# Two chunks of lead instead of three in the first stage of a two-layer graph network, and a slot's stores ahead of a wait

## The chip, the cores and the metric

The kernel runs on one core of a Trainium2 chip. The metric is device time in microseconds of one execution. Before the change it is 3119.2 us (median of 3 runs, 3116.59 to 3124.67).

## The reference, cut to what matters

The network has 50,000 nodes with 128 features and 50,000 edges sorted by destination. Two layers follow each other: attention over the incoming edges, then messages with a learned mask.

```python
h = relu(layernorm(x))
# layer 0: attention
xt = (h @ W.T + bias).reshape(n, 4, 32)
alpha_src = sum(xt * a_src, -1); alpha_dst = sum(xt * a_dst, -1)
alpha = leaky_relu(alpha_src[src] + alpha_dst[dst], 0.2)
ex = exp(alpha - segment_max(alpha, dst)[dst])
alpha = ex / (segment_sum(ex, dst)[dst] + 1e-16)
x = x + segment_sum(xt[src] * alpha, dst)
# layer 1: messages
h = relu(layernorm(x))
hid = relu(h[src] @ W1[:128] + h[dst] @ W1[128:] + b1)
mask = sigmoid(hid @ W2 + b2)
w = mask / (segment_sum(mask, src)[src] + 1e-9)
agg = segment_sum(w * h[dst], src)
x = x + relu(where(deg > 0, 0.5 * h + 0.5 * agg, h) @ Wl + bl)
```

## The kernel before, in words

Four stages follow one another: `nodes_in` (the one that changes), `attention`, `messages` and `nodes_out`. Scratch tables in HBM carry data between them: `by_src` (projected node rows with their source scores), `by_dst` (for every edge, its destination's row and score), `node_pairs` (node rows, their norm and their first-layer product), `sums`.

`nodes_in` works in slots. Node chunks are 1280 rows (10 per partition); there are 39 and a tail of 80 rows. Edge chunks are 10 columns of 128 edges; there are 39 and a tail of 2 columns. Slot n holds node chunk n and edge chunk n - LAG. All buffers (`pair_rows`, `src_rows`, `dst_rows`) come five-fold (NB = 5).

What each engine does for slot n:

- SyncE (SP) loads x into `pair_rows` four slots ahead (L675, before it the waits for `src_stored` and `stored` of the buffer's last use, that is of slot n - 1), then stores `by_src` (L680) and `node_pairs` (L681) once `mul_kept` says that they are complete, and `by_dst` (L685) once `e_kept` does.
- GpSimd (POOL) gathers destination rows of x by edge into `dst_rows`, 10 indirect DMAs a chunk (L705), up to five chunks ahead; a chunk waits for `e_stored`, the landing of the `by_dst` store that last used its buffer. After all 40 chunks it waits for every `by_src` store and begins the picks of the attention stage (L282, called at L713).
- VectorE takes statistics two slots ahead, of the node rows first (L579, after `x_in`) and then of the edge rows (L804, after `e_in`). It then moves slot n's products out of PSUM in four groups, `keep` (L847, L853), and keeps the edge scores (L862, L866). After the statistics of the tail's slot it marks edge runs once (`marks`, L743).
- ScalarE normalizes (L922, L928) and copies transposes out of PSUM; TensorE transposes (L966, L974) and multiplies (L985, L986 for nodes, L995 for edges).

`lagged_chunks` (L141) writes the slots out in order: the first ten are unrolled, then a loop over turns of five slots, then the rest are unrolled. Each engine runs its body in that order; there is no planner.

Of the kernel before, what the change touches and what calls it, by code (L numbers as in the profile page):

```python
# [28 lines left out]
D = 128  # L29
# [39 lines left out]
def wait_past(eng, sem, value):  # L69

    if isinstance(value, int) and value <= 0:
        return
    eng.wait_ge(sem, value)  # L73


def wait_apart(eng, past, sem, value):


    wait_past(eng, sem, value)
    if not isinstance(value, int):  # L80
        eng.sem_inc(past, 1)
# [23 lines left out]
def uses(buf, buffers):  # L105

    return len(range(buf, NCHUNKS + 1, buffers))
# [17 lines left out]
        body(*(at(c + i) for i in range(lead + 1)))  # L125


LAG = 3


class Slot:
# [9 lines left out]
def lagged_chunks(eng, body, lead):  # L141

    def chunk(c):
        if not 0 <= c <= NCHUNKS:
            return None
        if c < NCHUNKS:
            return Chunk(c, c % NB, c // NB)
        return Chunk(c, c % NB, c // NB, parts=TAIL, tiles=1)  # L150

    def at(n):
        if not 0 <= n <= NCHUNKS + LAG:
            return None
        return Slot(n, n % NB, chunk(n), chunk(n - LAG))

    def inside(k, i):
        n = NB * k + i
        return Slot(n, i % NB, Chunk(n, i % NB, k + i // NB), Chunk(n - LAG, (i - LAG) % NB, k + (i - LAG) // NB))

    turns = (NCHUNKS - lead) // NB
    for n in range(-lead, 2 * NB):
        body(*(at(n + i) for i in range(lead + 1)))
    with eng.Fori(2, turns) as k:
        for h in range(NB):
            body(*(inside(k, h + i) for i in range(lead + 1)))
    for n in range(NB * turns, NCHUNKS + LAG + 1):
        body(*(at(n + i) for i in range(lead + 1)))
# [434 lines left out]
def nodes_in(nc, m, k, e, first, joint, x, by_src, by_dst, pairs, spent):  # L603
# [6 lines left out]
    pair_rows = [m.sb(f"pair_rows{i}", [P, NC, PAIR]) for i in range(NB)]  # L610
# [22 lines left out]
    x_in = m.sems("in_x_landed", NB)  # L633
    e_in = m.sems("in_edges_landed", NB)
    src_stored = m.sems("in_src_stored", NB)
    stored = m.sems("in_stored", NB)
# [13 lines left out]
    def columns(ch):  # L650

        return NC if ch.parts == P else T - NCHUNKS * NC
# [13 lines left out]
    with nc.Block(no_gpsimd_drain=True) as block:  # L666
        @block.sync
        def _(sp):
            def body(now, _1, _2, _3, coming):
                if coming and coming.node:  # L670
                    ch = coming.node

                    wait_apart(sp, k.sp_past, src_stored[ch.buf], 16 * ch.turn)
                    wait_apart(sp, k.sp_past, stored[ch.buf], 16 * ch.turn)
                    sp.dma_start(pair_rows[ch.buf][0:ch.parts, 0:ch.tiles, 0:D], ch.rows(x, slice(0, D))).then_inc(x_in[ch.buf], 16)  # L675
                if now and now.node:
                    ch = now.node
                    part = (slice(0, ch.parts), slice(0, ch.tiles))
                    wait_apart(sp, k.sp_past, mul_kept, ch.c * NGROUPS + ch.groups())
                    sp.dma_start(ch.rows(by_src, slice(0, XT)), src_rows[ch.buf][part]).then_inc(src_stored[ch.buf], 16)  # L680
                    sp.dma_start(ch.rows(pairs, slice(0, PAIR)), pair_rows[ch.buf][part]).then_inc(stored[ch.buf], 16)  # L681
                if now and now.edge:
                    ch = now.edge
                    wait_apart(sp, k.sp_past, e_kept, ch.c + 1)
                    sp.dma_start(by_dst[:, bass.ds(ch.c * NC, columns(ch)), :],  # L685
                                 dst_rows[ch.buf][:, 0:columns(ch), :]).then_inc(e_stored[ch.buf], 16)

            for sem in spent:
                sp.sem_clear(sem)
            lagged_chunks(sp, body, lead=4)  # L690
            for h in range(-(-EC // NC)):
                wait_apart(sp, k.sp_past, e_stored[h], 16)
            sp.dma_start(first.dst[0][:, :, :], by_dst[:, 0:EC, :]).then_inc(first.streamed[0], 16)
            for h in range(NB):
                wait_apart(sp, k.sp_past, stored[h], 16 * uses(h, NB))
                wait_apart(sp, k.sp_past, e_stored[h], 16 * uses(h, NB))
# [201 lines left out]
        def _(act):  # L898
            def turn(slot, g):
                node, edge = slot.node, slot.edge  # L900
                if node and g < node.groups():
                    p = node.parts
                    q, b, j, n = node.group(g)
                    act.wait_ge(turn_done, q + 1)
                    wait_past(act, mul_done, q - 1)
                    act.activation(turned[b][:, 0:n, 0:p], ps_t[b][:, 0:n * D].rearrange("p (j f) -> p j f", j=n)[:, :, 0:p],
                                   ACT.Copy).then_inc(turn_kept, 1)
                if edge and g < edge.groups():
                    q, b, _, _ = edge.group(g)
                    j, n = edge_group(edge, g)  # L910
                    act.wait_ge(e_turn_done, q + 1)
                    wait_past(act, e_mul_done, q - 1)
                    act.activation(e_turned[b][:, 0:n, :], ps_e[:, 0:n * D].rearrange("p (j f) -> p j f", j=n),
                                   ACT.Copy).then_inc(e_turn_kept, 1)
# [38 lines left out]
        def _(pe):  # L953
# [4 lines left out]
            def turn_over(slot, g):  # L958
                node, edge = slot.node, slot.edge
                if node and g < node.groups():  # L960
                    p = node.parts
                    q, b, j, n = node.group(g)
                    pe.wait_ge(norm_done, q + 1)
                    wait_past(pe, turn_kept, q - 1)
                    for i in range(n):
                        ins = pe.transpose(ps_t[b][:, i * D:i * D + p], src_rows[node.buf][0:p, j + i, 0:D], k.ident[0:p, 0:p])  # L966
                    ins.then_inc(turn_done, 1)
                if edge and g < edge.groups():
                    q, b, _, _ = edge.group(g)
                    j, n = edge_group(edge, g)  # L970
                    pe.wait_ge(e_norm_done, q + 1)
                    wait_past(pe, e_turn_kept, q)
                    for i in range(n):
                        ins = pe.transpose(ps_e[:, i * D:(i + 1) * D], centred[edge.buf][:, j + i, :], k.ident[:, :])  # L974
                    ins.then_inc(e_turn_done, 1)

            def multiply(slot, g):
                node, edge = slot.node, slot.edge
                if node and g < node.groups():
                    p = node.parts  # L980
                    q, b, j, n = node.group(g)
                    pe.wait_ge(turn_kept, q + 1)
                    wait_past(pe, mul_kept, q - 1)
                    for i in range(n):
                        pe.matmul(ps_a[b][0:p, i * XT:(i + 1) * XT], turned[b][:, i, 0:p], k.proj[:, 0:XT], start=True, stop=True)  # L985
                        ins = pe.matmul(ps_b[b][0:p, i * D:(i + 1) * D], turned[b][:, i, 0:p], k.w1_src[:, :], start=True, stop=True)  # L986
                    ins.then_inc(mul_done, 1)
                if edge and g < edge.groups():
                    q, b, _, _ = edge.group(g)
                    j, n = edge_group(edge, g)  # L990
                    pe.wait_ge(e_turn_kept, q + 1)
                    if g == 0:
                        wait_past(pe, e_read, edge.c)
                    for i in range(n):
                        ins = pe.matmul(ps_s[:, (j + i) * HEADS:(j + i + 1) * HEADS], e_turned[b][:, i, :],  # L995
                                        k.proj[:, XT:XT + HEADS], start=True, stop=True)
                    ins.then_inc(e_mul_done, 1)
# [970 lines left out]
```

## Time and profile before

| | us |
|---|---|
| median of 3 runs | 3119.2 |
| the profiled execution's own time | 3122.65 |
| its span, first to last instruction | 3120.9 |
| POOL busy | 2166.0 (69%) |
| VectorE busy | 1942.1 (62%) |
| TensorE busy | 1297.3 (42%) |
| ScalarE busy | 1195.2 (38%) |
| mean granted TensorE clock | 0.675 |

Spans are read from the program's first instruction. The first stage runs from about 11 to 580 us. A row of a timeline gives start, duration, engine, line, operation, output and inputs, how many alike instructions it merges, and in brackets the idle time before it with what ended it ("issue" is time in which the engine waited for nothing that the profile shows). A row of DMA issues gives the size and the median time from issue to landing.

### The profile page before, as it was taken

What the parts mean: (1) busy time and instruction counts of PE and PEld (TensorE: products, weight loads), DVE (VectorE), ACT (ScalarE), POOL (GpSimd) and SP (SyncE); (2) the same over time, 40 slices, a digit from 0 to 9 for tenths busy, and PEclk for the clock granted to TensorE, in tenths of its full rate; (3) what the DMA queues carried; (4) which work ended last, traced back from release to release, by engine and by line L of the source; (5) the groups of instructions that cost most, each with busy time, mean ns of one, the idle gap of its engine ahead of it and who ended that gap; (6) DMA issues with size and microseconds to landing.
All of it is one profiled execution on the core that took longest, in us unless ns stands there. A gap on an engine that the chain in (4) does not pass through costs nothing. (4 is left out here: it accounts for less than half of the span.)

```text
span 3120.9 us, 35990 instructions
## 1 busy us (share of the span) xinstructions
PE 1297.3 (42%) x8254; PEld 1190.2 (38%) x8254; DVE 1942.1 (62%) x5782; ACT 1195.2 (38%) x2708; POOL 2166.0 (69%) x1973
## 2 busy tenths in 40 slices
PE   5777777412122221222234343344334433430766
PEld 5777777412111211122234333233333323320655
DVE  7666667687777767676757454445444443530999
ACT  5766666434333433333322211121122112111887
POOL 6776667677777777777778888888888888874000
PEclk9888878556555655556566666666566656665999
DMA  7888887534434443444333333333334444424996
GB/s 231 312 287 283 287 279 276 179 132 163 137 131 134 166 132 130 131 142 147 107 95 60 62 61 62 63 61 61 62 61 73 80 81 79 81 35 92 294 335 211
DMA packets 332502, 452.00 MB, mean 145 GB/s; under 512 B 43206, under 2 KB 272128, under 8 KB 327390
## 3 DMA queue, kind: packets, MB, share of 16 engines
q1 hardware_dynamic: 216542, 312.63, 29.2%
q0 software_dynamic: 113088, 137.57, 21.9%
q10 hardware_dynamic: 2752, 0.60, 0.1%
q14 instruction: 93, 0.76, 0.1%
q8 instruction: 27, 0.44, 0.1%
HBM read 209.19 MB, written 261.01 MB: 151 GB/s over the span
## 5 line engine op out<-in xcount | busy, mean ns | idle before, releaser
L1518 POOL DMA_INDIRECT sums<-me_out,me_to x392 | 634.2, 1618 | 150.4 <-issue 110.3
L705 POOL DMA_INDIRECT dst_rows<-in_x_dram,in_dst_at x392 | 373.2, 952 | 171.2 <-issue 113.9
L1510 POOL DMA_INDIRECT me_prod<-node_pairs,me_at x392 | 389.8, 995 | 121.5 <-issue 118.5
L1114 POOL DMA_INDIRECT node_pairs<-at_out,put_at x392 | 388.1, 990 | 119.4 <-issue 119.1
L282 POOL DMA_INDIRECT at_src<-by_src,src_at x392 | 374.7, 956 | 134.8 <-issue 118.5
L1400 PE MATMUL at_ps_t<-ident,at_h 128*128 128x128 f32 x392 | 102.0, 404 | 758.8 <-ACT at_h L1373 666.4
L1400 PEld LDWEIGHTS at_ps_t<-ident,at_h 128*128 128x128 f32 x392 | 72.1, 212 | 775.1 <-ACT at_h L1373 774.7
L1726 PE MATMUL me_ps_q<-w_dst,me_turned 128*128 128x128 f32 x784 | 141.7, 345 | 362.6 <-DVE me_prod L1641 362.6
L1582 DVE SCALAR_TENSOR_TENSOR me_same<-me_ps_r,me_keys,upto 128x128 f32<-128x128 f32 x392 | 115.3, 348 | 270.3 <-PE me_ps_r L1702 270.3
L1726 PEld LDWEIGHTS me_ps_q<-w_dst,me_turned 128*128 128x128 f32 x784 | 130.6, 254 | 372.4 <-issue 367.2
L1737 PE MATMUL me_ps_v<-me_msg,me_same 128*128 128x130 f32 x784 | 172.2, 351 | 202.4 <-DVE me_msg L1654 202.4
L1737 PEld LDWEIGHTS me_ps_v<-me_msg,me_same 128*128 128x128 f32 x784 | 149.1, 261 | 210.5 <-issue 180.1
L1635 DVE TENSOR_TENSOR me_to<-me_to_f,me_spill 128x14 int32<-128x14 f32 x28 | 4.9, 174 | 328.1 <-DMA sums<-me_out,me_to 328.0
L1853 ACT ACTIVATE no_mixed<-no_x,no_small 128x128 f32<-128x128 f32 x391 | 165.7, 486 | 70.0 <-DVE no_small L1818 70.0
L1677 ACT ACTIVATE me_turned<-me_ps_t 128x512 f32<-128x512 f32 x112 | 60.9, 544 | 316.9 <-PE me_ps_t L1715 316.7
L985 PE MATMUL ps_a<-proj,turned 128*128 128x132 f32 (+1 forms) x782 | 178.5, 315 | 7.6 <-DVE pair_rows L853 5.3
L986 PE MATMUL ps_b<-w_src,turned 128*128 128x128 f32 (+1 forms) x782 | 172.0, 307 | 0.0
L1281 DVE TENSOR_TENSOR at_out<-at_ps_p,b 128x512 f32<-128x512 f32 x112 | 67.4, 623 | 165.3 <-PE at_ps_p L1410 165.3
L1683 ACT ACTIVATE me_held<-me_logit,b 128x14 f32<-128x14 f32 x28 | 7.7, 276 | 421.4 <-DVE me_logit L1648 421.4
L922 ACT ACTIVATE src_rows<-pair_rows,small 128x128 f32<-128x128 f32 x391 | 166.4, 488 | 0.5 <-DVE small L840 0.5
L1373 ACT ACTIVATE at_h<-at_out,at_small 128x128 f32<-128x128 f32 x392 | 153.8, 479 | 26.7 <-DVE at_small L1259 26.7
L1689 ACT ACTIVATE me_out<-me_ps_v 128x390 f32<-128x390 f32 (+1 forms) x140 | 66.5, 475 | 241.2 <-PE me_ps_v L1739 194.8
(258 smaller groups left out, 4567.5 us busy)
## 6 DMA issues: line engine op xcount, KB each, us to landing
node_pairs<-pair_rows SPq DMA_DIRECT2D x39, 1300.0 KB, 7.6
at_dst<-by_dst SPq DMA_DIRECT2D x28, 924.0 KB, 8.5
by_src<-src_rows SPq DMA_DIRECT2D x39, 660.0 KB, 4.7
by_dst<-dst_rows SPq DMA_DIRECT2D x39, 660.0 KB, 8.7
sums<-blank SPq DMA_DIRECT2D x28, 910.0 KB, 6.4
no_total<-sums SPq DMA_DIRECT2D x39, 650.0 KB, 7.1
h_rev<-at_h SPq DMA_DIRECT2D x28, 896.0 KB, 3.8
me_h<-h_rev SPq DMA_DIRECT2D x196, 128.0 KB, 2.1
```

The lines of the kernel that those rows point to most:

```text
L282: pool.indirect_dma_start(self.rows[b][:, j, :], None, by_src[:, :], bass.IndirectOffsetOnAxis(self.at[b][:, j:j + 1], 0)).then_inc(self.p ...
L705: pool.indirect_dma_start(dst_rows[coming.buf][:, j, 0:D], None, x[:, :], bass.IndirectOffsetOnAxis(dst_at[coming.buf][:, j:j + 1], 0)).th ...
L922: ins = act.activation(src_rows[node.buf][0:p, j, 0:D], pair_rows[node.buf][0:p, j, 0:D], ACT.Relu, bias=s[0:p, 7, j:j + 1], scale=s[0:p, ...
L985: pe.matmul(ps_a[b][0:p, i * XT:(i + 1) * XT], turned[b][:, i, 0:p], k.proj[:, 0:XT], start=True, stop=True)
L986: ins = pe.matmul(ps_b[b][0:p, i * D:(i + 1) * D], turned[b][:, i, 0:p], k.w1_src[:, :], start=True, stop=True)
L1114: pool.indirect_dma_start(pairs[:, :], bass.IndirectOffsetOnAxis(put_at[b][:, j:j + 1], 0), out_rows[b][:, j, :], None, bounds_check=N - 1 ...
L1400: ins = pe.transpose(ps_t[:, i * P:(i + 1) * P], h_rows[b][:, EC - 1 - (j + i), :], k.ident[:, :])
L1510: pool.indirect_dma_start(prod[b][:, j, :], None, halves[:, :], bass.IndirectOffsetOnAxis(at_in[b][:, j:j + 1], 0)).then_inc(picked[b], 16)
L1518: pool.indirect_dma_start(sums[:, :], bass.IndirectOffsetOnAxis(at_out[b][:, i:i + 1], 0), out[b][:, i, :], None, compute_op=ALU.add).then ...
L1726: ins = pe.matmul(ps_q[g % 2][:, i * D:(i + 1) * D], turned[g % 2][:, i, :], k.w1_dst[:, :], start=True, stop=True)
L1737: ins = pe.matmul(into, same[b][:, j + i, :], msg[:, j + i, :], start=True, stop=not two)
L1853: ins = act.activation(mixed[ch.buf][0:p, j, :], x1[ch.buf][0:p, j, 0:D], ACT.Relu, bias=s[0:p, 5, j:j + 1], scale=s[0:p, 4, j:j + 1])
```

## The change

The lag between the node chunk and the edge chunk of a slot falls from three to two, and in SP's body the block that loads x for the slot four ahead, with its two waits, moves behind the stores of the slot at hand.

```diff
-LAG = 3
+LAG = 2
```

```diff
             def body(now, _1, _2, _3, coming):
-                if coming and coming.node:
-                    ch = coming.node
-
-                    wait_apart(sp, k.sp_past, src_stored[ch.buf], 16 * ch.turn)
-                    wait_apart(sp, k.sp_past, stored[ch.buf], 16 * ch.turn)
-                    sp.dma_start(pair_rows[ch.buf][0:ch.parts, 0:ch.tiles, 0:D], ch.rows(x, slice(0, D))).then_inc(x_in[ch.buf], 16)
                 if now and now.node:
                     ch = now.node
...
                     sp.dma_start(by_dst[:, bass.ds(ch.c * NC, columns(ch)), :],
                                  dst_rows[ch.buf][:, 0:columns(ch), :]).then_inc(e_stored[ch.buf], 16)
+                if coming and coming.node:
+                    ch = coming.node
+
+                    wait_apart(sp, k.sp_past, src_stored[ch.buf], 16 * ch.turn)
+                    wait_apart(sp, k.sp_past, stored[ch.buf], 16 * ch.turn)
+                    sp.dma_start(pair_rows[ch.buf][0:ch.parts, 0:ch.tiles, 0:D], ch.rows(x, slice(0, D))).then_inc(x_in[ch.buf], 16)
```

On SP, in the unrolled slots 3 and 4, the rows of before stand so (`in_x_dram` is x; every row is one DMA of 128 partitions):

```order
L675 DMA pair_rows<-in_x_dram 128x10x128
L680 DMA by_src<-src_rows 128x1320
L681 DMA node_pairs<-pair_rows 128x2600
L685 DMA by_dst<-dst_rows 128x1320
L675 DMA pair_rows<-in_x_dram 128x10x128
L680 DMA by_src<-src_rows 128x1320
L681 DMA node_pairs<-pair_rows 128x2600
L685 DMA by_dst<-dst_rows 128x1320
```

and of the changed kernel in slots 2 and 3, the first with an edge chunk:

```order
L674 DMA by_src<-src_rows 128x1320
L675 DMA node_pairs<-pair_rows 128x2600
L679 DMA by_dst<-dst_rows 128x1320
L686 DMA pair_rows<-in_x_dram 128x10x128
L674 DMA by_src<-src_rows 128x1320
L675 DMA node_pairs<-pair_rows 128x2600
L679 DMA by_dst<-dst_rows 128x1320
L686 DMA pair_rows<-in_x_dram 128x10x128
```

The x load of a slot has moved from in front of the three stores to behind them (its line is now L686); the number of DMAs is the same.

On VectorE, at the statistics of slot 2 (`stats` holds the raw statistics, `small` what is worked out of them), before:

```order
L579 BN_STATS stats<-pair_rows 128x6 x10
L816 TENSOR_TENSOR small<-stats 128x10
L817 TENSOR_TENSOR small<-stats 128x10
L818 TENSOR_TENSOR small<-stats 128x10
L822 TENSOR_TENSOR small<-small 128x10
L823 TENSOR_SCALAR small<-small 128x10
L824 TENSOR_SCALAR small<-small 128x10
L828 SCALAR_TENSOR_TENSOR small<-small 128x10
L847 TENSOR_TENSOR src_rows<-ps_a,proj_bias 128x396
```

and in the changed kernel:

```order
L579 BN_STATS stats<-pair_rows 128x6 x10
L804 BN_STATS stats<-dst_rows 128x6 x10
L793 COPY in_dst_at<-e_dst_pick 128x10
L816 TENSOR_TENSOR small<-stats 128x20
L817 TENSOR_TENSOR small<-stats 128x20
L818 TENSOR_TENSOR small<-stats 128x20
L822 TENSOR_TENSOR small<-small 128x20
L823 TENSOR_SCALAR small<-small 128x20
L824 TENSOR_SCALAR small<-small 128x20
L828 SCALAR_TENSOR_TENSOR small<-small 128x20
L847 TENSOR_TENSOR src_rows<-ps_a,proj_bias 128x396
```

The statistics of edge chunk 0 (L804) have moved into slot 2, ahead of the first products kept of slot 0 (L847). At the end there is one slot fewer with edges alone. POOL's instructions stand as before.

## Rows read from the trace of the kernel before

**Rows 1.** Groups by line, POOL: names, count | busy, mean ns | idle before, releasers.
```profile
L1518 POOL DMA_INDIRECT sums<-me_out,me_to x392 | 634.2, 1618 | 150.4 <-issue 110.3 <-DMA sums<-me_out,me_to 29.9 <-ACT me_out L1689 7.6
...
L282 POOL DMA_INDIRECT at_src<-by_src,src_at x392 | 374.7, 956 | 134.8 <-issue 118.5 <-DMA by_src<-src_rows 15.7 <-DVE at_out L1281 0.6
L705 POOL DMA_INDIRECT dst_rows<-in_x_dram,in_dst_at x392 | 373.2, 952 | 171.2 <-issue 113.9 <-DMA by_dst<-dst_rows 47.9 <-DVE in_dst_at L793 9.3
```
**Rows 2.** Timeline of POOL: first gather, three waits, first picks.
```profile
12.15 1.16 POOL L705 DMA_INDIRECT dst_rows<-in_x_dram,in_dst_at  x1 [9.04 <-DVE in_dst_at L793]
...
81.87 0.95 POOL L705 DMA_INDIRECT dst_rows<-in_x_dram,in_dst_at  x1 [6.99 <-DMA by_dst<-dst_rows]
...
120.23 0.95 POOL L705 DMA_INDIRECT dst_rows<-in_x_dram,in_dst_at  x1 [1.01 <-DMA by_dst<-dst_rows]
...
171.11 0.95 POOL L705 DMA_INDIRECT dst_rows<-in_x_dram,in_dst_at  x1 [0.83 <-DMA by_dst<-dst_rows]
...
563.13 0.95 POOL L282 DMA_INDIRECT at_src<-by_src,src_at  x1 [15.70 <-DMA by_src<-src_rows]
...
580.72 0.95 POOL L282 DMA_INDIRECT at_src<-by_src,src_at  x1 [0.30 <-issue]
```
**Rows 3.** Timeline of VectorE: edge statistics of slots 8, 16 and 39.
```profile
100.36 2.03 DVE L804 BATCH_NORM_STATS2 stats<-dst_rows 128x6 f32<-128x128 f32 x10 [8.57 <-DMA dst_rows<-in_x_dram,in_dst_at]
...
199.45 2.03 DVE L804 BATCH_NORM_STATS2 stats<-dst_rows 128x6 f32<-128x128 f32 x10 [1.28 <-DMA dst_rows<-in_x_dram,in_dst_at]
...
523.46 2.03 DVE L804 BATCH_NORM_STATS2 stats<-dst_rows 128x6 f32<-128x128 f32 x10 [6.74 <-DMA dst_rows<-in_x_dram,in_dst_at]
```
**Rows 4.** Timeline of VectorE: one turn of five slots, from slot 23's statistics.
```profile
301.96 2.02 DVE L579 BATCH_NORM_STATS2 stats<-pair_rows 128x6 f32<-128x128 f32 x10
...
312.41 2.02 DVE L579 BATCH_NORM_STATS2 stats<-pair_rows 128x6 f32<-128x128 f32 x10
...
325.20 2.02 DVE L579 BATCH_NORM_STATS2 stats<-pair_rows 128x6 f32<-128x128 f32 x10
...
335.67 2.02 DVE L579 BATCH_NORM_STATS2 stats<-pair_rows 128x6 f32<-128x128 f32 x10
...
340.26 2.03 DVE L804 BATCH_NORM_STATS2 stats<-dst_rows 128x6 f32<-128x128 f32 x10 [2.56 <-DMA dst_rows<-in_x_dram,in_dst_at]
...
373.84 2.02 DVE L579 BATCH_NORM_STATS2 stats<-pair_rows 128x6 f32<-128x128 f32 x10
```
**Rows 5.** Timeline of SP's queue: stores of one slot, then the x load.
```profile
301.94 0.36 SPq L680 DMA_DIRECT2D by_src<-src_rows  x1
...
303.18 0.72 SPq L685 DMA_DIRECT2D by_dst<-dst_rows  x1
309.14 0.58 SPq L675 DMA_DIRECT2D pair_rows<-in_x_dram  x1
```
**Rows 6.** DMA issues: count, KB each, median us to landing.
```profile
by_dst<-dst_rows SPq DMA_DIRECT2D x39, 660.0 KB, 8.7
...
pair_rows<-in_x_dram SPq DMA_DIRECT2D x39, 640.0 KB, 5.3
```
**Rows 7.** Busy time by stretch: length, busy per engine (count), PEclk, DMA share, GB/s.
```profile
301.90:312.40 10.50, 9.88 (x86) 9.67 (x85) 9.06 (x42) 9.24 (x29) 2.85 (x3) 0.95 0.87 322
312.40:325.20 12.80, 11.26 (x79) 10.94 (x79) 9.26 (x42) 10.43 (x32) 9.52 (x10) 0.79 0.93 325
```
**Rows 8.** Timeline of VectorE: the stage's last slots.
```profile
554.27 2.02 DVE L804 BATCH_NORM_STATS2 stats<-dst_rows 128x6 f32<-128x128 f32 x10
...
557.26 0.28 DVE L847 TENSOR_TENSOR src_rows<-ps_a,proj_bias 80x132 f32<-80x132 f32 x1
...
560.37 0.20 DVE L862 TENSOR_TENSOR e_scores<-ps_s,small 128x40 f32<-128x40 f32 x1 [2.23 <-PE ps_s L995]
560.72 0.48 DVE L804 BATCH_NORM_STATS2 stats<-dst_rows 128x6 f32<-128x128 f32 x2
...
567.06 0.20 DVE L862 TENSOR_TENSOR e_scores<-ps_s,small 128x40 f32<-128x40 f32 x1 [3.30 <-PE ps_s L995]
```

## The prediction, made before the result was known

> **What bounds the kernel now.** I read the groups of instructions by line first, then the timelines of GpSimd (POOL), VectorE (DVE) and SyncE (SP) over the first stage, and last the DMA issues and the busy shares by stretch. All times are microseconds; "0.3%" below is 9.4 us of the 3119.2 us median, about what a measurement of this kernel can tell from no change.
>
> The change touches only the first stage, so two questions decide: what sets the end of that stage, and whether a shift there reaches the end of the kernel. For the second, look at POOL [rows 1]. Its picks for the attention stage (L282) sat idle 134.8 us in all; 118.5 of that is the 0.30 us of issue time in front of each of 392 gathers, and 15.7 is one single wait, the first, for the last by_src store of the first stage. From then on POOL issues without a stop (the next stage's first pick at 580.72 has only its 0.30 us in front, [rows 2]), and the message stage's scatters (L1518) hold 110.3 us of issue and only some 37 us of real waits. So POOL is the bound from 563.13 on, and a shift of that first pick goes to the end one for one. The quantity to forecast is the moment at which the last node chunk's by_src store has landed.
>
> Inside the first stage nobody is the bound throughout. POOL gathers one edge chunk of 10 columns in (81.87 - 6.99 - 12.15) / 50 x 10 = 12.55 us [rows 2]; 40 chunks would need 502, the stage takes 551 up to the first pick. POOL has five buffers: chunk e+5 may start when chunk e has been stored, and that wait costs it 6.99, 1.01 and 0.83 us in the first 171 us [rows 2]. VectorE in turn waits for gathers, 8.57 us at 100.36 and 1.28 at 199.45 [rows 3]. In the loop, five slots form a turn of 71.9 us (301.96 to 373.84, [rows 4]): 10.45, 12.79, 10.47, then two longer ones of 38.2 together, with a gather wait of 2.56 in the first of these.
>
> **The change part by part.** I call A the moment a slot's scores are kept and its stores are issued.
>
> 1. *Edge chunks one slot earlier, at the start.* Statistics of slot 2 now hold edge chunk 0, so edge chunk e is used in slot e+2. Its five-buffer ring moves along (a chunk is also stored one slot earlier), so in the loop nothing changes between POOL and the slots. At the start it does: POOL's stalls before chunk 13 of 6.99 + 1.01 + 0.83 = 8.8 us go, but slot 16 (199.45, where VectorE does wait for its gather) now needs chunk 14 instead of 13, one more chunk of 12.55. Late by 12.55 - 8.8 = +3.7 us. Bounds: the lag from a chunk's last gather to its use differs, 100.36 - (81.87 + 12.25) = 6.2 us for chunk 5 and 199.45 - (171.11 + 24.8) = 3.5 for chunk 13 [rows 2, 3], worth 2.7 either way: +1 to +6.4; if none of the stalls goes, because a chunk stored one slot earlier still lands late, +12.5. I take +3.7, the rows' own balance. Slots 2 to 7 will show short gather waits where there were almost none; they are the same 3.7 us and not added.
>
> 2. *Stores ahead of the wait.* In the loop the store of a slot is issued when its result is ready (301.94 against 301.96 for the next slot's first statistics, [rows 4, 5]); the wait for the oldest stores ended long before. So moving the wait behind them releases nothing there. I cost this at 0, and below zero only in slots 2 to 4, where it frees no term of part 1 that I have not already removed.
>
> 3. *The load of x, moved behind the stores.* This is the price. Before, x for slot n+4 left 7.2 us after the stores of slot n-1 (309.14 against 301.94, [rows 5]), one slot ahead of the stores of slot n; now it leaves right behind those of slot n, so a whole slot later, and queued behind three stores on SP's queue. The last store is issued at A + 1.24 [rows 5] and lands 8.7 later [rows 6]: A + 9.9. The x load alone has 5.3 us from issue to landing as a median; its 0.655 MB at the 325 GB/s of a busy slot [rows 7] are 2.0 us. The lowest bound is A + 7.0 (issued at A + 1.7, beside the stores as if they were not there), the next A + 11.9 (it flows right behind the stores), the highest A + 15.2 (its whole latency on top of theirs). The rows of before put 7.2 + 5.3 = A + 12.5 for an x load that left late, and one queued earlier should be no later; three stores of four times its bytes are in flight, so the lowest is far from any row: I take A + 12.2. VectorE needs it at the beginning of the next-but-none slot: statistics of slot n+4 come one slot after A. Slots of 12.8 us and more cover it; those of 10.45 do not, and wait 1.75. There are two such in a turn; behind them comes the slot with the 2.56 us gather wait [rows 4], which absorbs as much, as POOL's gathers do not move: 2 x 1.75 - 2.56 = +0.9 per turn, and four turns lie between 230 and 516: +3.8 us. In the first 200 us the slots already go at POOL's 12.55, so no wait is added. Bounds: A + 7.0 gives 0, and with every wait in the turn left as it is nothing below that; A + 11.9 gives 4 x 0.3 = +1.4; A + 12.5 gives +6; A + 15.2, where the slots of 12.8 would wait too, about +28.
>
> A rule of the Trainium skill, "DMA: Bandwidth & Descriptors", section on queues, rings and completion order, speaks against this part: descriptors of one ring are consumed in order, while an engine goes round-robin between queues. By it the x load waits for all three stores of its own queue, and shares with the gathers of POOL's queue; that is the upper half of my bounds, A + 12 or later, and it is the first rival.
>
> 4. *The end of the stage.* There is one slot fewer, but look at what stands on the path [rows 8]. Statistics of 10 edge columns (2.02 us, at 554.27) come before the tail's last node result (557.26, without any wait) and its store, for which POOL waits until 563.13. In the changed kernel these statistics hold the last two columns (0.48 us, at 560.72): -1.5 us. The drained slot itself (560.37 to 567.06, 6.7 us) lies behind that store, beside 14 picks of 1.255 us which POOL goes through up to 580.72; its cover is those 17.6 us, and its gain is hidden. Were it on the path, -6.7.
>
> The gather wait of 6.74 us at 523.46 [rows 3] keeps its place: slot 39 waited for chunk 36 and now waits for chunk 37, whose ring slot has moved along.
>
> Sum: +3.7 + 0 + 3.8 - 1.5 = +6.0 us. The profiled execution took 3122.65 us (span 3120.9 and 1.8 around it), 3.45 above the median; on it the sum is 3128.7, on the median 3125.2. I predict 3125 us.
>
> **The rivals.**
>
> *The x load paces the stage (slower).* Place: VectorE's first statistics of each slot in the loop, L579, waiting for x. It decides from A + 13 on: then 2 x 2.55 - 2.56 = 2.5 us per turn, 10 in all, and the slots at 12.55 in the first 200 us gain waits as well, some 0.5 us in each of a dozen, 6. With +3.7 - 1.5 that makes +18, or 3137. For it: four transfers in a row fill the engines (share 0.87 and 0.93 with 322 and 325 GB/s, [rows 7]), so the queue has no slack in short slots. It would be worse where VectorE's wait lets TensorE run dry: in the slot of 10.45 its granted clock is 0.95, near the 2.4 GHz level, in the next one 0.79, between that and 1.2 GHz, and that slot is 2.3 us longer [rows 4, 7]. One flipped slot per turn is 9 us more. Against it: the long slots and the ring take back part of each wait.
>
> *The lead of POOL is kept (faster).* Place: the gather waits. If POOL, no longer stalled at 81.87, stays ahead of the slots through the loop, the waits of 2.56 in four turns and the 6.74 at the end go: -17.0; with +3.7 and -1.5 that is -14.8, or 3104. It decides once POOL is some 3 us further ahead relative to use than now. Against it: the same ring of five buffers resets the lead in every turn, since the long slot stores late; the chunk's use and its release have moved by the same slot.
>
> *The change does nothing.* The stores gain nothing in the loop (part 2) and x may land before the slot of 10.45 is over, as the lowest bound has it; then only part 1 and the end remain, +2.2, or 3121. It would be measured as no change, as would my forecast.
>
> **How the numbers follow.** My forecast with the third rival, both within 0.3%: 0.52. The x load, or a tighter ring at the start, so slower by over 9.4 us: 0.37. The lead kept, so faster by over 9.4 us: 0.11. The range for 8 in 10 leaves out a tenth below and a tenth above: from 3113 (most of the faster case lies under it) to 3143 (+24: x at A + 13.5 or flipped clocks). My likeliest case's own range is 3119 to 3129.
>
> **What would show it.** Right: gather waits on VectorE in slots 2 to 6 and none of 7 us on POOL near 82; waits of 1 to 2 us before L579 in every second short slot, ended by the x load; the gather wait in the turn smaller; the first pick at 566 to 572. Wrong: if the first pick comes before 560, the lead was kept; if turns take 75 us and more, x paces them; if the first pick moves and the end does not, POOL was not the bound behind it.

## The result and the profile after

The changed kernel takes 3102.56 us (median of 5 runs, 3097.44 to 3105.29) against 3120.96 of the kernel before beside it: ratio 0.9944, 95% interval 0.9931 to 0.9958. It is 0.56% faster. The forecast was 3125, no change, with a range from 3113 up; the direction was wrong.

First the groups of instructions by line of the changed kernel, as in [rows 1] (count | busy, mean ns | idle before, releasers):

```profile
L282 POOL DMA_INDIRECT at_src<-by_src,src_at x392 | 374.9, 956 | 143.8 <-issue 118.5 <-DMA by_src<-src_rows 24.7 <-DVE at_out L1281 0.6
L705 POOL DMA_INDIRECT dst_rows<-in_x_dram,in_dst_at x392 | 373.7, 953 | 143.6 <-issue 114.8 <-DMA by_dst<-dst_rows 19.3 <-DVE in_dst_at L793 9.5
...
L579 DVE BATCH_NORM_STATS2 stats<-pair_rows 128x6 f32<-128x128 f32 x391 | 79.3, 278 | 33.8 <-DMA pair_rows<-in_x_dram 32.7 <-issue 0.9
L804 DVE BATCH_NORM_STATS2 stats<-dst_rows 128x6 f32<-128x128 f32 x392 | 79.2, 277 | 14.0 <-DMA dst_rows<-in_x_dram,in_dst_at 13.9
```

The same view of the kernel before has two rows on VectorE that the prediction never used:

```profile
L579 DVE BATCH_NORM_STATS2 stats<-pair_rows 128x6 f32<-128x128 f32 x391 | 79.6, 277 | 33.6 <-issue 33.6
L804 DVE BATCH_NORM_STATS2 stats<-dst_rows 128x6 f32<-128x128 f32 x392 | 79.2, 277 | 31.6 <-DMA dst_rows<-in_x_dram,in_dst_at 31.4
```

In front of the node statistics, L579, the kernel before stood idle for 33.6 us with no releaser at all ("issue"). The changed kernel has 0.9 of that, and 32.7 of waits for x instead. The waits for gathers (L804) fell from 31.4 to 13.9, POOL's for `by_dst` from 47.9 [rows 1] to 19.3.

Where those 33.6 us lay, the timeline of VectorE before shows (start, duration, ..., idle before it), here at the start of two turns of the loop. The loop has five turns; the waits stand where its code begins anew, four times:

```profile
283.73 1.26 DVE L579 BATCH_NORM_STATS2 stats<-pair_rows 128x6 f32<-128x128 f32 x6 [3.52 <-issue]
289.71 0.87 DVE L579 BATCH_NORM_STATS2 stats<-pair_rows 128x6 f32<-128x128 f32 x4 [4.72 <-issue]
...
355.60 1.26 DVE L579 BATCH_NORM_STATS2 stats<-pair_rows 128x6 f32<-128x128 f32 x6 [3.73 <-issue]
361.56 0.87 DVE L579 BATCH_NORM_STATS2 stats<-pair_rows 128x6 f32<-128x128 f32 x4 [4.70 <-issue]
```

One slot in five waits twice: once before its first statistic, and again behind the sixth of ten. The two waits lie where a turn of the loop begins, one in each of the two long slots of [rows 4]. The same stretch after:

```profile
290.09 2.03 DVE L579 BATCH_NORM_STATS2 stats<-pair_rows 128x6 f32<-128x128 f32 x10 [2.35 <-DMA pair_rows<-in_x_dram]
...
302.18 2.02 DVE L579 BATCH_NORM_STATS2 stats<-pair_rows 128x6 f32<-128x128 f32 x10
...
314.51 2.03 DVE L579 BATCH_NORM_STATS2 stats<-pair_rows 128x6 f32<-128x128 f32 x10 [1.79 <-DMA pair_rows<-in_x_dram]
...
326.35 2.03 DVE L579 BATCH_NORM_STATS2 stats<-pair_rows 128x6 f32<-128x128 f32 x10
...
339.03 2.03 DVE L579 BATCH_NORM_STATS2 stats<-pair_rows 128x6 f32<-128x128 f32 x10 [2.10 <-DMA pair_rows<-in_x_dram]
...
354.02 2.03 DVE L579 BATCH_NORM_STATS2 stats<-pair_rows 128x6 f32<-128x128 f32 x10 [0.29 <-issue]
...
366.60 2.03 DVE L579 BATCH_NORM_STATS2 stats<-pair_rows 128x6 f32<-128x128 f32 x10
```

Five slots now take 366.60 - 302.18 = 64.4 us, where they took 71.9 [rows 4]; no slot is interrupted, and every second one waits about 2 us for x. SP's queue shows why (answering [rows 5]):

```profile
302.16 0.36 SPq L674 DMA_DIRECT2D by_src<-src_rows  x1
...
303.39 0.70 SPq L679 DMA_DIRECT2D by_dst<-dst_rows  x1
304.51 1.05 SPq L686 DMA_DIRECT2D pair_rows<-in_x_dram  x1
```

The x load is issued 2.35 us behind the first store, and the statistics that it releases start at 314.51: 12.35 behind it, almost the A + 12.2 of the prediction.

At the end of the stage POOL's last gather and its first pick stand so (answering [rows 2]):

```profile
519.48 0.95 POOL L705 DMA_INDIRECT dst_rows<-in_x_dram,in_dst_at  x1 [0.30 <-issue]
545.11 0.95 POOL L282 DMA_INDIRECT at_src<-by_src,src_at  x1 [24.69 <-DMA by_src<-src_rows]
```

The first pick moved from 563.13 to 545.11, by -18.0; the span from 3120.9 to 3103.5, by -17.4. So the whole gain was made in the first stage, and it reached the end one for one. POOL ended its gathers at 520.4 instead of 547.4, 27 sooner, and gave 9 of that back in a longer wait for the last `by_src` store (24.7 for 15.7).

Last, the traffic of instructions on its own DMA queue (packets, MB, share of 16 engines), before:

```profile
q14 instruction: 93, 0.76, 0.1%
```

and after:

```profile
q14 instruction: 73, 0.60, 0.1%
```

Each packet is 0.76 MB / 93 = 8 KB. Between 200 and 480 us, the loop's stretch, the trace's records hold 21 of them before, five in each turn, and 2 after, neither behind 222 us. Around the first pair of waits shown above, they begin at 280.6, 281.1, 287.8, 291.4 and 319.3 us; the waits last from 280.2 to 283.7 and from 285.0 to 289.7, so three of the five begin inside them. The suspicion follows that VectorE waited for its own code.

### The profile page after: what moved, and what is told of

Same layout as the page of the kernel before. It is cut to its first block and busy times, and to the rows that moved or that the text cites. A ratio compares the mean times of both kernels' runs of the same rounds, so it can differ in the third digit from the quotient of the medians.

```text
span 3103.5 us, 35934 instructions
## 1 busy us (share of the span) xinstructions
PE 1288.7 (42%) x8254; PEld 1181.9 (38%) x8254; DVE 1942.6 (63%) x5773; ACT 1193.7 (38%) x2707; POOL 2165.7 (70%) x1973
## 5 line engine op out<-in xcount | busy, mean ns | idle before, releaser
L705 POOL DMA_INDIRECT dst_rows<-in_x_dram,in_dst_at x392 | 373.7, 953 | 143.6 <-issue 114.8
```

The costliest lines, as they stand in the source:

```text
L705: pool.indirect_dma_start(dst_rows[coming.buf][:, j, 0:D], None, x[:, :], bass.IndirectOffsetOnAxis(dst_at[coming.buf][:, j:j + 1], 0)).th ...
```

## The experiments

**Theory A, the place of the code.** VectorE's loop (`lagged_chunks`) is 265 instructions in both kernels. It begins at instruction 574 of VectorE's program before, and at 588 after: a lag of two puts ten edge statistics and their index copy, waits and keeps into the unrolled slot 2, which stands ahead of the loop. Code arrives in pieces; a loop that touches four is fetched anew in each turn, one that touches three is kept. The change to lag and order gained nothing itself. **Theory B, the change itself:** the lag or the new order takes away what VectorE waited for. To move the code without moving any work, instructions were added in a branch of VectorE's program that is never entered with these inputs (the sort of unsorted edges).

| kernel | lag | SP's order | loop at | median us | ratio to before, 95% | L579 idle without releaser | waits for x | waits for gathers | first pick |
|---|---|---|---|---|---|---|---|---|---|
| before | 3 | old | 574 | 3118.7 to 3123.2 | 1 | 33.6 | 0 | 31.4 | 563.1 |
| after | 2 | new | 588 | 3102.6 | 0.9944, 0.9931 to 0.9958 | 0.9 | 32.7 | 13.9 | 545.1 |
| e1_shift14 | 3 | old | 588 | 3090.4 | 0.9907, 0.989 to 0.9925 | 1.2 | 0 | 34.0 | 529.7 |
| e2_shift_back | 2 | new | 702 | 3132.5 | 1.0038, 1.0024 to 1.0051 | 35.5 | 29.7 | 11.0 | 578.9 |
| e3_lag_only | 2 | old | 588 | 3099.0 | 0.9928, 0.9915 to 0.9942 | 1.2 | 0 | 50.4 | 542.1 |
| e4_stores_only | 3 | new | 574 | 3117.4 | 0.9993, 0.998 to 1.0006 | 34.7 | 22.3 | 2.8 | 551.1 |
| e5_lag_only_back | 2 | old | 702 | 3130.8 | 1.0028, 1.0014 to 1.0043 | 34.4 | 0 | 47.4 | 576.6 |
| e6_stores_only_14 | 3 | new | 588 | 3093.0 | 0.9901, 0.9883 to 0.992 | 0.9 | 32.3 | 2.5 | 536.6 |
| e7_shift4 | 3 | old | 578 | 3122.2 | 1.0001, 0.9987 to 1.0014 | 38.0 | 0 | 35.7 | 568.0 |
| e8_shift118 | 3 | old | 692 | 3097.1 | 0.9919, 0.9899 to 0.9939 | 1.2 | 0 | 42.3 | 540.0 |

(Waits and the first pick in us, from the one profiled execution of each kernel. Three groups of runs, each with its own runs of the kernel before, hence its two ends. In the padded kernels L579, L705, L804 and L1205 are L581, L707, L806 and L1207.)

**e1_shift14**, the kernel before with its code moved:

```diff
                 v.tensor_copy(e.dst_f[:, :], pairs[:, :, 1])
+                for _ in range(14):
+                    v.memset(scrap[:, 0:1], 0.0)
                 v.tensor_copy(e.dst[:, :], pairs[:, :, 1]).then_inc(placed, 1)
```

> The kernel before, with 14 memsets added on VectorE inside the branch that sorts unsorted edges (never entered, as the edges are sorted): the code of the first stage's loop starts 14 instructions further on, as in the changed kernel; no executed instruction changes. Theory A (place of the code): VectorE's idle time on 'issue' in the loop, 33.6 us in 8 waits before, goes, and the stage then runs at POOL's pace of 12.55 us a chunk: 25 to 35 us faster, 3086 to 3096. Theory B (the lag itself, or the order of the stores, removed those waits): the 8 waits stay, within 3 us of the kernel before.

Measured: 0.9907. Nothing that is executed differs, and the waits are gone. In the groups by line:

```profile
L282 POOL DMA_INDIRECT at_src<-by_src,src_at x392 | 374.6, 956 | 130.8 <-issue 118.2 <-DMA by_src<-src_rows 11.7 <-DVE at_out L1283 0.6
...
L581 DVE BATCH_NORM_STATS2 stats<-pair_rows 128x6 f32<-128x128 f32 x391 | 79.2, 278 | 1.3 <-issue 1.2
```

The first pick comes 33.4 us sooner and the span ends 32.7 sooner. Of all kernels with the full work this one and e6 have the lowest ratios (the intervals of e3, e8 and e12 overlap with theirs); both beat the changed kernel.

**e2_shift_back**, the changed kernel with `range(114)` in the same place, so that the loop stands 128 from where it was before.

> The changed kernel, with 114 memsets added in the same branch that is never entered, so that the loop's code starts 128 instructions after its place in the kernel before. Theory A, if code is fetched in blocks of 8 KB or 128 instructions: 8 waits on 'issue' of some 33 us in all come back, less what the waits for x would have cost anyway: 15 to 33 us slower than the changed kernel, 3118 to 3136. Theory B: stays at 3102 within 3 us, no such waits.

Measured: 1.0038, slower than before, with the waits back, at the very places of the kernel before (behind six statistics, then four):

```profile
231.04 1.26 DVE L581 BATCH_NORM_STATS2 stats<-pair_rows 128x6 f32<-128x128 f32 x6 [3.46 <-issue]
237.38 0.87 DVE L581 BATCH_NORM_STATS2 stats<-pair_rows 128x6 f32<-128x128 f32 x4 [5.08 <-issue]
```

So lag and order together, with the code in an equal place, cost 0.38% (11.8 us), and B falls: they take away none of these waits.

**e3_lag_only**, the kernel before with `LAG = 2`; the loop lands at 588 by itself.

> Only the lag of two, SP's order as before (x load ahead of the stores). The loop's code lies where it does in the changed kernel. Theory A: no waits on 'issue'; no waits for x either (32.7 us in 16 waits in the changed kernel), so slots go at POOL's 12.55 us: 3090 to 3098, faster than the changed kernel by 5 to 12 us. Theory B with the lag as cause: no waits on 'issue', too, so this run tells only whether the order of the stores is needed; if the order of the stores is the cause, the waits on 'issue' stay and the time is about 3124.

Measured: 0.9928, without those waits. **e4_stores_only**, the changed kernel with `LAG = 3`; the loop is back at 574.

> Only SP's new order (stores ahead of the wait and the x load), lag of three. The loop's code on VectorE lies where it does in the kernel before. Theory A: the waits on 'issue' stay, waits for x of 1 to 3 us before every second slot come on top: 3121 to 3135. Theory B with the order of the stores as cause: the waits on 'issue' go, about 3100.

Measured: 0.9993, with the waits. In both the waits are as A has them: of the two parts of the change, only the lag moves VectorE's code. Both times miss A's ranges: e3 is 1 us above its own (3098.95), and e4 3.6 us below its own (3117.42), because the 22.3 us of waits for x, which A put on top, cost nothing.

**e5_lag_only_back** (e3 and 114 memsets) and **e6_stores_only_14** (e4 and 14) fill the table.

> Lag of two with SP's old order, and 114 memsets in the branch that is never entered, so that the loop's code stands at instruction 702 of VectorE's program (574 and one block of 128). Theory (place of the code): the waits without a releaser in front of the loop's L579 are back, 33 to 36 us in 8, with about 20 fetches of instructions between 200 and 480 us; time about 29 us above the same without padding (3099), so 3120 to 3132. No waits for x, since the order is the old one. Rival (a lag of two by itself frees VectorE of these waits): none of them, and 3099.

> Lag of three with SP's new order, and 14 memsets in the branch that is never entered (loop at instruction 588). Theory: no waits without a releaser (about 1 us in all), waits for x on L579 as in the new order at 574 (22 us) or more, and the time near that of the old order at 588 (3090) with a few us for the waits for x: 3088 to 3100. Rival (the new order and the old place need each other): stays at 3117.

Measured: 1.0028 and 0.9901, both inside what A expected. The place is now worth the same in every pair: 0.9907 (lag 3, old order), 0.9901/0.9993 = 0.9908 (new order), 0.9928/1.0028 = 0.9900 (lag 2), 0.9944/1.0038 = 0.9906 (both). That is 28 to 31 us, against some 34 us of waits without a releaser.

**e7_shift4** and **e8_shift118**, the kernel before with 4 and with 118 memsets, look for the edge of a piece.

> The kernel before with 4 memsets in the branch that is never entered: the loop starts at 578. Theory (the 265 instructions of the loop touch four blocks of 128 instead of three): they still touch four, so the waits stay, 30 to 36 us in 8, and the time is that of before within 0.3%; the edge of the block has moved 4 instructions toward the loop's start, so the second wait of each turn stands behind two BN_STATS instead of six. Rival (any shift of the code removes the waits): no waits, 3090.

> The kernel before with 118 memsets in the branch that is never entered: the loop starts at 692, ten instructions short of one whole block from where it stood. Theory: it touches three blocks, so no waits without a releaser (about 1 us) and 3085 to 3098, as with 14. Rival (more than some hundred instructions of shift, or padding as such, brings the waits, as in the changed kernel with 114 more): waits of some 34 us and 3118.

Measured: 1.0001 with the waits (38.0 us, 2 more than expected), and 0.9919 without. With 4 more instructions the second wait stands four statistics earlier, behind two:

```profile
291.43 0.48 DVE L581 BATCH_NORM_STATS2 stats<-pair_rows 128x6 f32<-128x128 f32 x2 [3.76 <-issue]
297.00 1.64 DVE L581 BATCH_NORM_STATS2 stats<-pair_rows 128x6 f32<-128x128 f32 x8 [5.08 <-issue]
```

The edge stayed where it was while the loop moved across it. In the kernel before the loop's first instruction is 574 and its seventh statistic 581, so an edge lies in front of 581, and with pieces of 128 the next ones in front of 709, 837 and 965. The loop at 574 ends with 838: it reached into a fourth piece by two instructions. At 578 and 702 it touches four as well, at 588 and 692 three. The other rival, that padding as such brings the waits, falls with e8. That a piece is 128 instructions rests on the return of the same split with 128 more (e2, e5) and on 8 KB per packet; the Trainium skill ("Advanced Engine Details and Errata", section ISA Cache) has 16 KB and 256 instructions for it. On VectorE the runs differ from it; packets of 16 KB do occur here, but on the other instruction queue, q8 (27 packets, 0.44 MB, the same in the kernels before and after).

**A second loop says the same, and costs nothing.** VectorE's loop of the attention stage is 338 instructions. It starts at 1341 before and at 1355 in e1, and the edges go on to 1349, 1477 and 1605: four pieces before, three in e1. The first operation of its turn, before and in e1:

```profile
L1199 DVE COPY score_in<-peak 128x4 f32<-128x4 f32 x28 | 5.4, 193 | 27.2 <-issue 27.1
```

```profile
L1201 DVE COPY score_in<-peak 128x4 f32<-128x4 f32 x28 | 6.0, 216 | 0.0
```

Of all fourteen kernels, the nine in which this loop touches four pieces wait 27.0 to 29.4 us there, and the five in which it touches three (e1, e6, e9, e11, e12) not at all. The packets of q14 in the whole execution count both loops: 93 or 94 where both are fetched anew, 73 or 74 where only the second is, 48 or 49 where neither is. But from the first pick to the end of the span it is 2557.8 us before and 2558.5 in e1: in that stage POOL sets the pace, and the waits are hidden. So the whole gain of e1 comes from the first loop.

**The lag's own price.** With the code in an equal place the lag of two costs 1.0028 or 0.9928/0.9907 = 1.0021 with the old order (6.6 to 8.7 us), 1.0045 or 1.0043 with the new one (13 to 14). Three of the four pairs are clear of each other's intervals; e3 against e1 (1.0021) is not. Look at POOL's wait between its last gather and the first pick, of e3:

```profile
L282 POOL DMA_INDIRECT at_src<-by_src,src_at x392 | 374.9, 956 | 144.5 <-issue 117.3 <-DMA by_src<-src_rows 25.3 <-DVE at_out L1281 1.8
```

It is 11 to 16 us in all six kernels above with a lag of three, and 25 to 31 in all four with two: one gathered chunk (12.55 us) more. POOL's last gather, on the other hand, ended nearly as before (518.0 in e1, 516.7 in e3). Since a slot's statistics take the node rows and the edge rows together, the last node slot now waits for one chunk more of a POOL that sets the pace. That this is the whole price is argued, not shown; two pairs test it.

**e9_eight_lag3** and **e10_eight_lag2** leave out a fifth of the gathers (from e1 and from e3; the edits of the count waited for and of the zeros written at the start are not printed here):

```diff
-                    for j in range(columns(coming)):
+                    for j in range(min(8, columns(coming))):
```

> Lag of three, SP's old order, the loop's code at 593 (three blocks), and POOL gathers 8 of the 10 columns of every edge chunk; the other two columns keep the zeros written once at the start, so a fifth of the destination rows is left out. POOL then needs 10.04 us a chunk instead of 12.55 and is through its 39 chunks some 100 us sooner. Theory (with the fetches gone POOL's gathers pace the slots, and a lag of two makes the last node slot wait for one chunk more): the gather waits on L806 nearly vanish, the first pick follows the last node slot alone, and this kernel stands within 3 us of the same with a lag of two. Time below the 3090 of ten columns, 3055 to 3090. Rival (the lag costs elsewhere, in the start or in the slots): the lag of two is again 6 to 9 us slower than this.

> The same with a lag of two (8 of 10 columns gathered, SP's old order, loop at 593). Theory: within 3 us of the lag of three with 8 columns, since POOL has its chunks ready long before they are used. Rival: 6 to 9 us slower.

Measured: 3052.47 (0.978, 0.9761 to 0.98) and 3057.06 (0.9795, 0.9774 to 0.9816). The medians are 4.6 apart, between what theory and rival expected, and the intervals overlap: this pair does not decide. Their profiled executions even stand the other way round (first pick at 499.9 in e9 and 496.7 in e10). The wait in front of the first pick still grows with the lag of two, from 15.8 to 27.4 us, one chunk again. The expectation also missed in another point: POOL was not through 100 us sooner, its last gather ended at 484.1 against 518.0 in e1, and VectorE's waits for gathers fell only from 34.0 to 14.8. The groups by line of e9:

```profile
L282 POOL DMA_INDIRECT at_src<-by_src,src_at x392 | 374.6, 956 | 134.9 <-issue 118.2 <-DMA by_src<-src_rows 15.8 <-DVE at_out L1285 0.9
L707 POOL DMA_INDIRECT dst_rows<-in_x_dram,in_dst_at x314 | 299.7, 954 | 181.3 <-issue 90.5 <-DMA by_dst<-dst_rows 81.9 <-DVE in_dst_at L797 8.9
```

The ring of five buffers holds it back (81.9 us of waits for `by_dst`), so it stays bound to the slots.

**e11_lag4** and **e12_lag4_stores_first** go the other way, `LAG = 4` in the kernel before and in the changed one (loop at 560, three pieces).

> Lag of four, SP's old order, all columns; the loop's code stands at 560 (three blocks). Theory (POOL paces, and each slot of lag moves the last node slot by one chunk of 12.55 us against POOL's last gather): the first pick's wait for by_src behind POOL's last gather, 11 to 15 us with a lag of three and 25 to 31 with two, falls to 0 to 3. But the first chunks are stored one slot later, so POOL's wait in front of chunk 5 grows from 6 to some 18 us, and POOL's last gather may come up to 12 later. Sum 0 to 12 us faster than the lag of three at 588 (3090): 3078 to 3091. Rival (two is slow for another reason than POOL's pace): the wait in front of the first pick stays above 8 us.

> Lag of four and SP's new order, loop at 560. Theory: as the lag of four with the old order, and the new order costs nothing beyond it where gathers are late (as with a lag of three: 3093 against 3090): 3078 to 3094, with 20 to 35 us of waits for x on L579 that mostly take the place of waits for gathers. Rival (the new order costs what its waits for x add up to): 10 us or more above the old order.

Measured: 3103.14 (0.9942, 0.9924 to 0.996) and 3097.6 (0.9927, 0.9909 to 0.9944): not faster than the lag of three at 588 (0.9907), and above both ranges that theory gave. Its mechanism shows, though; POOL of e11:

```profile
91.89 0.95 POOL L705 DMA_INDIRECT dst_rows<-in_x_dram,in_dst_at  x1 [16.81 <-DMA by_dst<-dst_rows]
...
535.62 0.95 POOL L282 DMA_INDIRECT at_src<-by_src,src_at  x1 [0.30 <-issue]
```

The wait for `by_src` is gone (only the usual 0.30 of issue is left), and the wait before chunk 5 grew from 6.05 in e1 to 16.81. But POOL's last gather ended at 535.3, 17.3 later than in e1 (up to 12 was expected), so the first pick came 5.9 later in spite of the shorter wait. The rest is the further drained slot, which the expectation forgot. POOL's fifteenth pick, the first behind the stage's end:

```profile
558.25 0.95 POOL L282 DMA_INDIRECT at_src<-by_src,src_at  x1 [5.36 <-POOLq L666]
```

L666 opens the block of the first stage, where all engines wait for one another at the end. The last edge scores are kept 11.6 us after the first pick in e1 and 17.1 after it in e11; POOL's 14 picks take 17.6 and hide the first, but no longer the second with what follows it. In e1 the same pick has 0.3 us in front, in e12 8.28. Together 5.9 and 5.1 us, and the span is 3098.4 for 3088.2, 10.2 longer. So a lag of four loses at the other end. In e12 the new order's waits for x, 34.2 us, again cost nothing (3097.6 for 3103.14); its rival wanted 10 us or more on top.

## Why the prediction was wrong

**A shift of the first pick goes to the end one for one: right.** -18.0 and -17.4 after, -33.4 and -32.7 in e1, +15.8 and +17.0 in e2. It breaks where the stage ends late, as with a lag of four: +5.9 and +10.2 in e11 against e1.

**The step that failed: the turn of 71.9 us was carried over as it stood ("in the loop nothing changes between POOL and the slots").** Measured, a turn takes 64.4. The turn of [rows 4] was read by the starts of its slots, and its "two longer ones of 38.2" were taken as given. What made one of them long was not asked: 8.4 us of idle time without a releaser in each turn (3.73 + 4.70), 33.6 in all, which stood at L579 in the very view that was read first. The prediction weighed the change by what its lines do, and not by the 14 instructions of VectorE that they move ahead of a loop. The order of slot 2 had them in sight, but they were read only as work. The place of the code is worth 28 to 31 us, and no rival held it; so the range missed by 10 us.

**The rival nearest in time, the lead of POOL kept (3104), was not the cause.** Waits for gathers did fall, to 13.9. But e1 is faster still with 34.0 of them, and e2 has 11.0 and is slower than before. That its 3104 lies within 2 us of the measured time is luck. The prediction's own sign for it, a first pick before 560, came true (545.1) for another cause.

**Edge chunks one slot earlier, less the end: forecast +3.7 - 1.5 = +2.2, measured 6.6 to 8.7 with the old order.** The term took the stalls before chunk 13, 8.8 us, as gone. They moved instead: POOL's last gather ended only 1.3 sooner (e3 against e1) and 2.2 (e5 against before), while the last node slot fell a whole chunk behind it. The upper bound of that step, +12.5, "if none of the stalls goes", was nearer. A step that should have been doubted is "keeps its place": slot 39 waits for chunk 37, and that chunk was not moved along.

**The x load: its moment right, the count wrong.** It lands at A + 12.4 for the forecast 12.2. The Trainium skill ("DMA: Bandwidth & Descriptors", Queues, rings and completion order) has descriptors of one ring consumed in order; the trace agrees, with 12.35 us and not the A + 7.0 of a load that flows beside the stores. But VectorE waits for it in 16 slots, those of the first 200 us too, and not in eight. With a lag of three these waits take the place of waits for gathers (31.4 to 2.8 in e4, 34.0 to 2.5 in e6) and cost nothing: 0.9993 and 0.9901/0.9907 = 0.9994. With two the new order reads 1.0010 and 1.0016 dearer, 3 to 5 us, where +3.8 was forecast; the intervals are wider than that, so it isn't shown. The term's highest bound, +28, was also added up too low: it leaves out the slots of 12.8 that it names, 15.2 - 12.8 = 2.4 us in each of four turns, and comes to some 37.

**Stores ahead of the wait gain nothing: right** (e4, e6). **The drained slot is hidden: right** for the change; the first score waited 11.0 us for picks in the changed kernel:

```profile
564.05 0.26 DVE L1205 TENSOR_TENSOR score<-at_src,at_dst 128x56 f32<-128x56 f32 x1 [11.00 <-DMA at_src<-by_src,src_at]
```

Taken together, the change itself costs 11.8 us where 6.0 was forecast, and the code's place gives back 29.

What stays open: whether the extra chunk is the lag's whole price, how the lag and the new order add up to more than each (whether 13 to 14 us of lag under the new order differ from 6.6 to 8.7 under the old), and whether a POOL wholly off the pace would make the lag free.

## What to carry to other kernels

An edit that adds or removes instructions ahead of a loop also moves the loop's code; before a gain is put down to the edit, move the code alone, with a few instructions in a branch that is never taken, and see what is left. In a profile, idle time without a releaser that comes back once per turn of a loop, at the same instruction, is worth a look beside the waits for data: here 33.6 us in eight gaps went with 14 instructions that are never executed. It is worth removing only where that engine is on the path: the same kind of gap, 27 us in the attention stage, cost nothing beside a busier POOL. And where two streams share a slot, changing their lag moves the end of one against the other by about a chunk of the slower one: the wait behind the last gather was 25 to 31 us with a lag of two, 11 to 16 with three, and gone with four, where the drained slots came out from under POOL's picks instead.

## What the runs showed of the hardware

VectorE waits for its own code: a loop of 265 instructions whose code touches four pieces of 128 was held up for 3.3 to 5.6 us twice in each turn but the first, with five fetches of 8 KB per turn; the same loop in three pieces ran with 0.3 to 1.2 us of such waits in all. All fourteen kernels fall on one side or the other by this alone (574, 578 and 702 against 560, 588, 593 and 692, whatever the lag and the order). The loop of 338 instructions in the attention stage follows the same edges in all fourteen: 27.0 to 29.4 us of such waits in four pieces, none in three, without cost, since POOL was the bound there. In the first stage, 14 instructions that are never executed were worth 0.93% of the kernel's time.
